# A quarter of one ScalarE square moved to GpSimd, and x split without its factor of 16

### What is the reference?

```python
def _L0_gnn_ref(x, adj, mean_relation, precision_relation, W):          # 4 kernels k
    diff = (adj[..., None] - mean_relation) ** 2
    w = exp(-0.5 * diff / (1e-14 + precision_relation ** 2))
    w = w / sum(w, axis=-1, keepdims=True)                              # over the 4 kernels
    ws = sum(w, axis=2)                                                 # one number per row and kernel
    return einsum('bknd,nod->bkno', ws[..., None] * x[:, :, None, :], W)

x = layernorm(x + _L0_gnn_ref(...))
x = layernorm(x + _L1_gnn_ref(...))   # routed expert, adj @ (x @ W), batch norm, relu
```

### What does the change do?

From tile 14 on ScalarE squares columns 256 to 1023 of the solo kernel only. GpSimd makes columns 0 to 255 of `adj_in`: a tensor_scalar with the two per-partition scalars (spread and bias), then a tensor_tensor product with itself, both in place, after `cut_x(n + 2)` and before the norm of a pair. ScalarE's solo exponential waits for both parts. For every tile, x is no longer multiplied by 16 in `cut_x` before it is split, and the epsilon of the layer norm follows.

```diff
-X_SCALE = 2.0 ** 4
+POOL_SQ = 256
+SQ_FROM = 14
...
                 pool.wait_ge(x_landed[m % X_RING], 16 * (m // X_RING + 1))
-                g.tensor_scalar(tile, tile, X_SCALE, 1.0, ALU.mult, ALU.mult).then_inc(pool_xs, 1)
-                pool.wait_ge(pool_xs, m + 1)
                 wait(pool, x_turned[m % 2], 16 * (m // 2))
...
+            def square(m):
+                cols = adj_in[:, m % ADJ_RING, 0:POOL_SQ]
+                pool.wait_ge(act_sq, NK * m + NK - 1)
+                g.tensor_scalar(cols, cols, spread_of[:, SOLO:SOLO + 1], neg_mu[:, SOLO:SOLO + 1],
+                                ALU.mult, ALU.add).then_inc(pool_line, 1)
+                pool.wait_ge(pool_line, m - SQ_FROM + 1)
+                g.tensor_tensor(cols, cols, cols, ALU.mult).then_inc(pool_sq, 1)
...
-                ... X1_SCALE ** -2, LN_EPS * (X_SCALE / X1_SCALE) ** 2,
+                ... X1_SCALE ** -2, LN_EPS / X1_SCALE ** 2,
...
                 if n + 2 < TILES:
                     cut_x(n + 2)
+                if SQ_FROM <= n < TILES:
+                    square(n)
                 if n % 2 == 1 and 0 <= n - 3 < TILES:
                     norm_pair((n - 3) // 2)
...
-            def square(n, k, to):
-                s.activation(to, adj_in[:, n % ADJ_RING, :], ACT.Square, bias=neg_mu[:, k:k + 1],
+            def square(n, k, to, first=0):
+                s.activation(to, adj_in[:, n % ADJ_RING, first:NR], ACT.Square, bias=neg_mu[:, k:k + 1],
                              scale=spread[k]).then_inc(act_sq, 1)
...
             def weigh_solo(n):
                 act.wait_ge(act_sq, NK * n + NK)
+                wait(act, pool_sq, n - SQ_FROM + 1)
                 wait(act, dve_ws, NK * n - 1)
...
-                    square(n, SOLO, adj_in[:, n % ADJ_RING, :])
+                    first = POOL_SQ if n >= SQ_FROM else 0
+                    if first:
+                        act.wait_ge(act_sq, NK * n + NK - 1)
+                    square(n, SOLO, adj_in[:, n % ADJ_RING, first:NR], first)
                     weigh_solo(n)
```

### What does the profiler show before the change?

The page is one execution under the profiler, slowest core; times in us unless marked ns, Lnnn a source line. Parts: engine busy times, 40 slices in busy tenths (PEclk is TensorE's granted clock), DMA queues, the critical chain, the costliest instruction groups (busy, mean ns, idle before and its releaser), DMA issues.

```text
span 879.7 us, 12505 instructions
## 1 busy us (share of the span) xinstructions
PE 754.9 (86%) x3922; PEld 356.9 (41%) x3922; DVE 754.6 (86%) x1643; ACT 767.0 (87%) x774; POOL 688.3 (78%) x772
## 2 busy tenths in 40 slices
PE   1444469899999999999999999999999999997771
PEld 1111124344444444444444444444444444444561
DVE  2999988899999999999999999999999992226995
ACT  6999998999999999999999999999999961115983
POOL 6799999999988888888888888888888622003795
PEclk9766669999999999999999999999999999998996
DMA  8799886888897779787987797779786728219999
GB/s 234 221 263 263 188 243 167 219 201 201 206 240 192 193 192 239 193 192 193 238 194 190 195 240 192 192 181 251 193 192 168 156 75 344 96 64 381 358 386 388
DMA packets 251253, 191.71 MB, mean 218 GB/s; under 512 B 210098, under 2 KB 210098, under 8 KB 245170
## 3 DMA queue, kind: packets, MB, share of 16 engines
q1 hardware_dynamic: 251042, 190.90, 79.5%
q10 hardware_dynamic: 144, 0.00, 0.0%
HBM read 91.78 MB, written 48.76 MB: 160 GB/s over the span
## 4 chain that ended last, share of the span: by engine, by line
ACT 43%; DVE 32%; PE 16%; POOL 5%; issue 3%; DMA 1%; DVEq 0%; POOLq 0%; ACTq 0%
DVE ps_t L982 23%; ACT wgt L669 15%; PE ps_z L1152 9%; ACT ps_t L678 7%; ACT ps_t L680 7%; ACT adj_in L663 6%; ACT ps_t L674 6%; DVE x_in L966 4%; DVE wgt L944 4%; PE ps_o L1170 3%; PE ps_h L1138 2%; PE ps_t L1170 2%; POOL adjT L615 2%; POOL x1p L615 1%; ACT ps_z L772 1%
## 5 line engine op out<-in xcount | busy, mean ns | idle before, releaser
L1152 PE MATMUL ps_z<-adjT,x1p 128*128 128x512 f16 x1536 | 342.2, 380 | 0.2 <-POOL x1p L563 0.2
L1138 PE MATMUL ps_h<-w0T,x_turn 128*128 128x512 f16 x768 | 194.6, 408 | 76.5 <-DVE x_in L966 66.4
L982 DVE TENSOR_TENSOR ps_t<-ps_t,wgt 128x1024 f32<-128x1024 f32 x192 | 234.9, 1223 | 19.3 <-ACT ps_t L674 18.4
L944 DVE SCALAR_TENSOR_TENSOR wgt<-wgt,ps_t 128x1024 f32<-128x1024 f32 x192 | 224.7, 1214 | 16.3 <-ACT ps_t L680 16.3
L1152 PEld LDWEIGHTS ps_z<-adjT,x1p 128*128 128x128 f16 x1536 | 150.3, 98 | 182.1 <-issue 1.9
L663 ACT ACTIVATE wgt<-adj_in,neg_mu 128x1024 f32<-128x1024 f32 x192 | 205.6, 1134 | 7.4 <-POOL neg_mu L581 7.3
L669 ACT ACTIVATE wgt<-wgt 128x3072 f32<-128x3072 f32 x64 | 176.5, 2757 | 0.0
L1170 PE MATMUL ps_o<-zT,w_sel 128*128 128x512 f16 x696 | 159.7, 379 | 0.8 <-ACT adj_cut L707 0.8
L1138 PEld LDWEIGHTS ps_h<-w0T,x_turn 128*128 128x128 f16 x768 | 74.9, 103 | 184.7 <-issue 108.1
L526 POOL TENSOR_TENSOR adj_cut<-adj_in,adj_cut 128x1024 f16<-128x1024 f32 x64 | 136.6, 2134 | 5.3
L1170 PEld LDWEIGHTS ps_o<-zT,w_sel 128*128 128x128 f16 x696 | 68.1, 98 | 83.1 <-DVE zT L909 1.2
(11 more groups left out here) (221 smaller groups left out, 789.9 us busy)
## 6 DMA issues: line engine op xcount, KB each, us to landing
adj_in<-in_adj_dram SPq DMA_DIRECT2D x64, 512.0 KB, 4.1
x_in<-in_x_dram SPq DMA_DIRECT2D x64, 256.0 KB, 4.3
x_spill<-x_in SPq DMA_DIRECT2D x28, 512.0 KB, 3.4
out_spill<-o_stage SPq DMA_DIRECT2D x50, 256.0 KB, 3.5
w_sel<-w_planes SPq DMA_DIRECT2D x8, 1024.0 KB, 7.8
adjT<-x_spill SPq DMA_DIRECT2D x6, 1024.0 KB, 9.0
out_dram<-adjT SPq DMA_DIRECT2D x5, 1024.0 KB, 6.4
adjT<-out_spill SPq DMA_DIRECT2D x4, 1024.0 KB, 13.3
```

Of the source, the lines that this page charges most:

```text
L944: v.scalar_tensor_tensor(out=wgt[:, m % 2, j, :], in0=wgt[:, m % 2, j, :], scalar=SUM_SCALE / W0_SCALE, in1=tot, op0=ALU.mult, op1=ALU.mul ...
L982: v.tensor_tensor(tot, tot, wgt[:, n % 2, j, :], ALU.add).then_inc(dve_tot, 1)
L1138: last = te.matmul(ps_h[:, n % 2, :], xT[:, n % 2, left, c, :], w0T[:, right, c, :], start=(c + i == 0), stop=(c == C - 1 and i == 2))
L1152: last = te.matmul(ps_z[:, u % 2, :], x1p[:, b % 2, left, t, k * P:(k + 1) * P], adjT[:, b % 2, right, t, half * HALF:(half + 1) * HALF], ...
```

### How long did it take before?

| | |
|---|---|
| median of three | 882.88 us |
| the profiled execution | 881.45 us, its span 879.7 us |
| busy share PE / DVE / ACT / POOL | 86% / 86% / 87% / 78% |
| busy in 400 to 460 us, PE / DVE / ACT / POOL | 58.69 / 57.25 / 59.40 / 52.91 of 60 us |
| granted TensorE clock there | 1.00 |
| the same in 100 to 160 us | 44.29 / 51.96 / 54.63 / 55.61 of 60 us, clock 0.81 |
| chain that ended last | ACT 43%, DVE 32%, PE 16%, POOL 5% |

### Faster or slower?

The edit hardly moved the run time (-0.34%).

The changed kernel takes 879.88 us (median, 878.73 to 880.47) against 882.39 us before: 0.9966 of the time, 95% interval 0.9953 to 0.9979, a gain of 2.5 us. The profiled execution has a span of 876.9 us against 879.7 us.

What follows compares the result with a forecast made beforehand. The prediction took GpSimd to become the bound, its pair at 22.3 us against 21.92: +8.8 us over 22 pairs, less about 0.8 us in the first three and perhaps 1 us before tile 14, about +7 us: 889.5 us, range 878 to 895.

Steps and rivals of the forecast that it cites:

- the sum: Whole kernel: +8.8 us from tile 14 on, less gains in the first three pairs and before tile 14, about +7 us.
- at most 0.29: ScalarE's solo square from tile 14 on: the quarter given away, of 1.14 us, is at most 0.29 us.
- 0.14 us a tile: Loop of ScalarE and VectorE: the part of ScalarE's saved quarter that can shorten the loop.
- the strongest way to the other side: GpSimd's two instructions take 0.9 us, its pair fits in 21.65 us, time about 875.5 us; chance of faster 0.22.
- the sum of GpSimd's pair: GpSimd's own work in two tiles: 20.93 - 1.41 + 2.80 = 22.3 us, above the pair's 21.92 us.
- A removed scaling: GpSimd, scaling of x: 0.62 + 0.085 us of gap each, 1.41 us for the two in a pair.
- An added square: GpSimd, two instructions on 256 columns: 1.40 us a tile with gaps, 2.80 us a pair.
- forecast loss of 0.4 us for each of 22 pairs: Tile 14 on: ScalarE's solo exponential waits for GpSimd's square in 22 of 25 pairs, +8.8 us.
- Some three pairs: From tile 14 on: GpSimd's slack lasts some three pairs, which gain about 0.8 us.
- Perhaps 1 us: Before tile 14: the lighter GpSimd, running without idle around 100 us, gives perhaps 1 us.

### Why was the prediction wrong?

The forecast was 889.5 us, slower by some 7 us, because GpSimd would become the bound. Measured were 879.88 us against 882.39 us. The time lies inside the stated range, 878 to 895 us, but that is owed to the width of the range: the sum had the wrong sign.

The main cause of the outcome has two sides. It did not become slower because GpSimd's work in a pair of tiles came to 21.88 us and not to 22.3, just below the 21.92 us that a pair took before. It became faster because the loop of ScalarE and VectorE got shorter: the shorter square on ScalarE takes 0.075 us off a tile of 10.96 us, the rest of its 0.21 us being lost to VectorE's third row sum. Two kernels show the second side. With ScalarE's square cut to 768 columns and nothing put on GpSimd instead (those columns left unsquared), the tile fell to 10.865 us and no further. With 128 columns on GpSimd instead of 256 it fell to the 10.885 us of the changed kernel. With x unscaled but no square moved, the tile stayed at 10.96 us and the kernel took 883.02 us against the 883.14 us of the kernel before, timed beside it: taking out the scaling was by itself worth nothing in time.

Point by point:

- That ScalarE gives away a quarter of a square and can cash in only part of it was right. The sizes were not. The quarter is 0.21 us and not "at most 0.29", as the square took 0.924 us instead of 1.137. And 0.14 us a tile was taken from the gap between the end of the row sum (405.85) and the end of the square (406.01), but the exponential starts 0.12 us after the row sum has ended. Before, that would have been 405.97, against its start at 406.04, which leaves 0.07 us. So the strongest way to the other side, 875.5 us, was out of reach even with room on GpSimd. The Trainium skill ("ScalarE: Activation LUTs", section "What ACT_TABLE_LOAD costs") gives an ACTIVATE 0.833 ns per column, an estimate of 0.213 us for 256 columns; the trace agrees, with 1.137 us for 1024 and 0.924 us for 768 columns.
- The step that failed was the sum of GpSimd's pair, "20.93 - 1.41 + 2.80 = 22.3 us, above 21.92". The pair is 21.88 us. GpSimd opens every pair's norm with the same instruction, and in the changed kernel it starts 23 pairs later, at 684.66 instead of 181.34 us, without one wait in between, which is 21.88 us a pair; two of them:

```profile
465.88 0.19 POOL L556 TENSOR_SCALAR rstd<-y_mv 128x2 f32<-128x2 f32 x1
487.76 0.19 POOL L556 TENSOR_SCALAR rstd<-y_mv 128x2 f32<-128x2 f32 x1
```

  Two terms were off, both against the change. A removed scaling is worth 0.82 us and not 0.705, by the kernel without scaling and square (19.30 us a pair, against 20.93): besides the instruction and its gap, the gap ahead of the next instruction went, 3.3 us in 40 before, 0.0 after (some 0.03 us of the 0.82 stay unexplained). An added square costs 1.29 us and not 1.40, since (21.88 - 19.30) / 2 = 1.29: its product takes 0.614 us and not 0.67, and its first instruction has no gap ahead of it. Together 0.44 us a pair, all of the forecast loss of 0.4 us for each of 22 pairs.
- That GpSimd's slack is decisive was right. With the scaling left in and the square moved, GpSimd's pair was 23.53 us and the kernel took 922.22 us in its one execution. The removed factor buys the room for the square, with nothing to spare: 21.88 us against the 21.77 us of two short tiles, or 21.82 us on average with every eighth tile, in which an expert is chosen and which takes 11.01 us, as the kernel with 128 columns takes 534.56 us for 49 steps. "Some three pairs" until the slack is used up was therefore wrong too: GpSimd, which had waited 3.04 us just ahead of tile 14, is overtaken so slowly that ScalarE first waits for it at tile 40, 13 pairs on, and three steps from one tile's solo exponential to the next one's (to tiles 42, 48 and 50) become 11.00 or 11.01 us instead of 10.89, 0.36 us in all:

```profile
479.51 0.61 POOL L549 TENSOR_TENSOR adj_in<-adj_in 128x256 f32<-128x256 f32 x1
479.89 0.08 DVE L962 DVE_READ_ACCUMULATOR wgt<-wgt,ps_t 128x1 f32 x1
...
480.21 1.03 ACT L689 ACTIVATE ps_t<-adj_in 128x1024 f32<-128x1024 f32 x1 [0.29 <-POOL adj_in L549]
```

  The product ends at 480.12 and the row sum at 479.97; this is the first of the three.
- Another 0.65 us went in one place of the changed kernel, tile 54 (11.54 us), to weights that landed late:

```profile
602.62 2.76 PE L1188 MATMUL ps_o<-zT,w_sel 128*128 128x512 f16 x12 [0.92 <-DMA w_sel<-w_planes]
...
605.42 0.60 ACT L722 ACTIVATE o_stage<-ps_o 128x512 f32<-128x512 f32 x1 [0.67 <-PE ps_o L1188]
```

  The request went out at 593.54 us, and at 593.17 us in the kernel with 128 columns, where no product waited. Whether GpSimd's lateness delayed it is not shown. These 1.0 us, 0.36 and 0.65, are the difference to the kernel with 128 columns from tile 14 to 63 (535.57 against 534.56 us).
- "Perhaps 1 us" before tile 14 for the lighter GpSimd was not there: tile 0 to 13 took 146.95 us after and 146.84 us before, and 147.61 us with x unscaled alone. The prediction gave no row for this term.

What stays open: 1.32 of the 2.8 us between the two profiled executions are one step, from tile 13 to 14, in which TensorE's granted clock was 0.57 before (a mean over 4 us that it spent in part at each of its two levels, 1.2 and 2.4 GHz) and 1.00, the upper level, after. In the profiles of six kernels it fell there in three: before, with x unscaled alone, and (0.75) with x scaled and the square moved. It stayed at 1.00 in the three that have x unscaled and a shorter square, though that square first runs after the dip. One execution of each does not show whether this is chance or goes with the kernel, so it is not settled how the medians' 2.5 us divide between the 1.58 us of pace and this. The interval of the ratio stands for a gain of 1.9 to 4.1 us, so the pace alone falls just short of it.

### What carries over to other kernels?

When two engines take turns around one buffer, the gain from a shorter instruction ends at the other engine's chain. Count from when an instruction has been seen to start behind its releaser (0.12 us here), not from the releaser's end. Move just enough work to reach that point: 128 columns gave the pace of 256 here, with GpSimd's slack kept.

When a nearly full engine gets one instruction for another, a sum of single durations is not good enough: 0.44 us in 22 decided between slower and faster. A pair's own work, the time from one pair to the next less the wait in it, is the number to measure; what a gap is worth is seen only when it goes.

### What did the runs show of the hardware?

GpSimd's tensor_tensor of f32 by f32 takes 0.401 us for 128 and 0.614 us for 256 columns, 1.66 ns a column, and with one f16 operand 1.16 and 2.13 us for 512 and 1024, 1.90 ns a column. The Trainium skill ("GPSIMD Engine Reference", section "3.1 Elementwise — side-by-side cycle accounting") puts it at about 2.6 cycles an element at 1.2 GHz, by which 256 columns would be an estimated 0.55 us ahead of any fixed cost; the traces' slopes are below that, and the measured durations are what counts here.

One more semaphore to wait for, ahead of ScalarE's exponential, goes with 0.02 us a tile (10.885 against 10.865 us), though it had long been reached in nearly every tile. The two kernels also differ in GpSimd's two instructions, so the semaphore is not shown to be the cause.

VectorE's split of the expert's weights, all in SBUF, takes 1.19 us undisturbed. Beside a tensor_tensor of GpSimd it took up to 3.11 us, and in other executions GpSimd's, 2.13 us by itself, was the longer one. First the kernel with x unscaled alone, then the changed one:

```profile
68.28 2.13 POOL L531 TENSOR_TENSOR adj_cut<-adj_in,adj_cut 128x1024 f16<-128x1024 f32 x1
...
68.39 3.09 DVE L1015 SCALAR_TENSOR_TENSOR zT<-adjT,zT 128x1024 f16<-128x1024 f32 x1
70.37 1.59 POOL L538 TENSOR_SCALAR x_turn<-x_in 128x512 f16<-128x512 f32 x1
```

```profile
68.50 1.59 DVE L1015 SCALAR_TENSOR_TENSOR zT<-adjT,zT 128x1024 f16<-128x1024 f32 x1
69.10 2.98 POOL L531 TENSOR_TENSOR adj_cut<-adj_in,adj_cut 128x1024 f16<-128x1024 f32 x1
```

The 3.09 us made one step 12.48 us instead of 10.96. The Trainium skill ("GPSIMD Engine Reference", section "1. Specifications") says that GpSimd shares its SBUF interfaces with VectorE and contends with instructions that have two SBUF inputs; the traces agree. A kernel whose GpSimd runs at another phase meets such collisions elsewhere: 3.11 us in the kernel with 128 columns went with a step of 12.50 us, and 2.58 and 2.70 us in the kernel without a square on GpSimd with steps of 11.97 and 12.09 us. With them, the way from tile 0 to 13 took between 146.7 and 148.8 us in six kernels that hardly differ there.
